# Second layer's projection: units ordered by first halves, second pair staged in the last stacks' blocks, every stack copy issued by SyncE

## What was changed

For the second layer the list of units is new: the first halves of the first two pairs (u = 0 to 3) come ahead of the second half of x, then their second halves, then the third pair. The second pair (u = 2, 3) is staged in the arena, in the blocks of the stacks of heads 10 and 11; these stacks are written only once the second pair's copies have landed. The second pair is now copied by halves of the rows, as the first pair was. All copies of both layers are issued by SyncE. A layer's copies are 24 in the first layer, as before, and 80 in place of 64 in the second. The last pair's shifts also wait for the second pair's copies. The load of the first rows of adj moves behind the first 16 copies.

```diff
+FIRST_UNITS = [("x", k, 0) for k in range(KT)] + [("qk", u, 0) for u in range(2)]
-UNITS = ([("x", k, 0) for k in range(KT)] + [("qk", u, 0) for u in range(2)] + [("v", t, 0) for t in range(2)]
+UNITS = (FIRST_UNITS + [("v", t, 0) for t in range(2)]
          + [("x", k, 1) for k in range(KT)] + [("v", 2, 0)] + [("qk", u, 1) for u in range(2)]
          + [("qk", 2, 0), ("qk", 2, 1), ("v", TPC - 1, 0)] + [("qk", u, c) for u in range(3, QK) for c in range(NC)]
+         + [("v", t, 1) for t in range(TPC, QT)],
+         FIRST_UNITS + [("qk", 2, 0), ("qk", 3, 0), ("v", 0, 0)] + [("x", k, 1) for k in range(KT)] + [("v", 1, 0)]
+         + [("qk", u, 1) for u in range(4)] + [("v", 2, 0), ("qk", 4, 0), ("qk", 4, 1)]
+         + [("v", 3, 0), ("qk", 5, 0), ("qk", 5, 1)]
          + [("v", t, 1) for t in range(TPC, QT)])
...
-HELPED = (5, 12)
+SHIFTS = {("qk", 3, 1): 0, ("qk", 4, 1): 1, ("qk", 5, 1): 2}
 COPIES = ([(u, 1, (0, 1)) for u in range(QK)],
-          [(u, c, (part,)) for c in range(NC) for part in range(2) for u in range(2)]
-          + [(u, 1, (part,)) for u in range(2, QK) for part in range(2)])
+          [(u, 0, (part,)) for part in range(2) for u in range(4)]
+          + [(u, 1, (part,)) for u in range(QK) for part in range(2)])
...
 def halved(layer, m):
 
-    return layer == 1 and m == 0
+    return layer == 1 and m <= 1
...
 def stack_sem(layer, m, is_k):
 
+    if (layer, m) == (1, 1):
+        return 3 + is_k
     return 2 if (layer, m, is_k) == (1, KT - 1, 1) else is_k
...
-        def copy_stacks(eng, b, l, u, chunk, parts, mine):
+        def copy_stacks(eng, b, l, u, chunk, parts):
...
+            if l == 1 and m == KT - 1 and parts == (0,):
+
+                wait_alone(eng, stacked[3 + is_k], b * staged(1, KT - 1, 3 + is_k) + staged(1, 1, 3 + is_k))
+                wait_alone(eng, shifted[is_k], b * KT + 2)
             if parts == (0,):
-                wait_alone(eng, proj_hi, b * 2 * SPLIT + l * SPLIT + splits_through(n - 1))
+                wait_alone(eng, proj_hi, b * 2 * SPLIT + l * SPLIT + splits_through(l, n - 1))
...
@@ staging @@
             if l != 1:
                 return arena[:, pair_col(u % 2, part, u // 2):pair_col(u % 2, part, u // 2) + N]
+            if u // 2 == 1:
+
+                c = stack_col(u % 2, HEADS[1] - 2 + part)
+                return arena[:, c:c + N]
             if u != QK - 1:
                 return stg[:, u % 2, part, :]
...
@@ SyncE @@
-                        first_weights(sp, l, range(4))
-                        sp.wait_ge(x_ready, b * QT + QT)
-                        sp.dma_start(adj_rows(l, 0), adj[b, 0:P, :]).then_inc(adj_in[0], 16)
+                        for u in range(4):
+                            unit_weights(sp, l, u)
+                        sp.dma_start(f32(wv[:]).rearrange("p h k n -> p (h k n)"), d_v[l]).then_inc(wv_in, 16)
                     for u, c, parts in COPIES[l]:
-                        copy_stacks(sp, b, l, u, c, parts, 0)
+                        copy_stacks(sp, b, l, u, c, parts)
+                        if l == 1 and (u, c, parts) == (3, 0, (0,)):
+
+                            sp.wait_ge(x_ready, b * QT + QT)
+                            sp.dma_start(adj_rows(l, 0), adj[b, 0:P, :]).then_inc(adj_in[0], 16)
                         if u + 4 < QK and c == 1 and 1 in parts:
...
                             unit_weights(sp, l, u + 4)
-                        if u == 3 and 1 in parts:
+                        if u == 3 and c == NC - 1 and 1 in parts:
...
@@ GpSimd @@
-                for u, c, parts in COPIES[0]:
-                    copy_stacks(pool, b, 0, u, c, parts, 1)
-
+
+                wait_alone(pool, proj_done, b * 2 * PROJ + done(0, "x", KT - 1, 1))
...
-                for u, c, parts in COPIES[1]:
-                    copy_stacks(pool, b, 1, u, c, parts, 1)
...
@@ ScalarE, hi_unit @@
-                    if l == 1 and c == 0 and 0 < i // 2 and i != QK - 1:
-
-                        wait_stacks(act, b, l, m - 1, is_k)
-                        act.wait_ge(shifted[is_k], b * KT + m)
+                    if l == 1 and c == 0 and i == QK - 2:
+
+                        wait_stacks(act, b, l, 0, is_k)
+                        act.wait_ge(shifted[is_k], b * KT + 1)
...
@@ VectorE, after lo_unit @@
-                        if l == 1 and UNITS[n][0] == "qk" and UNITS[n][2] == 1:
-                            if UNITS[n][1] % 2:
-                                dve.wait_ge(proj_hi, b * 2 * SPLIT + l * SPLIT + splits_through(n))
-                                shift_unit(dve.tensor_copy, UNITS[n][1])
+                        if l == 1 and UNITS[1][n] in SHIFTS:
+                            sm = SHIFTS[UNITS[1][n]]
+                            dve.wait_ge(proj_hi, b * 2 * SPLIT + l * SPLIT + splits_through(l, done(1, "qk", 2 * sm + 1, 1) - 1))
+                            if sm == KT - 1:
+
+                                wait_stacks(dve, b, 1, 1, 1)
+                                dve.wait_ge(shifted[1], b * KT + 2)
+                            shift_unit(dve.tensor_copy, 2 * sm + 1)
```

More of the change, by code:

```diff
@@ L45 @@
 QK = 2 * KT
-UNITS = ([("x", k, 0) for k in range(KT)] + [("qk", u, 0) for u in range(2)] + [("v", t, 0) for t in range(2)]
+FIRST_UNITS = [("x", k, 0) for k in range(KT)] + [("qk", u, 0) for u in range(2)]
+UNITS = (FIRST_UNITS + [("v", t, 0) for t in range(2)]
          + [("x", k, 1) for k in range(KT)] + [("v", 2, 0)] + [("qk", u, 1) for u in range(2)]
          + [("qk", 2, 0), ("qk", 2, 1), ("v", TPC - 1, 0)] + [("qk", u, c) for u in range(3, QK) for c in range(NC)]
+         + [("v", t, 1) for t in range(TPC, QT)],
+         FIRST_UNITS + [("qk", 2, 0), ("qk", 3, 0), ("v", 0, 0)] + [("x", k, 1) for k in range(KT)] + [("v", 1, 0)]
+         + [("qk", u, 1) for u in range(4)] + [("v", 2, 0), ("qk", 4, 0), ("qk", 4, 1)]
+         + [("v", 3, 0), ("qk", 5, 0), ("qk", 5, 1)]
          + [("v", t, 1) for t in range(TPC, QT)])
-PROJ = len(UNITS)
+PROJ = len(UNITS[0])
 SPLIT = PROJ - QT
@@ L71, with done, splits_through @@
 NORM_LAST = (7, 8, 9)
[L74 to L81, removed]
+def done(l, kind, i, c):
+    return UNITS[l].index((kind, i, c)) + 1
+def splits_through(l, n):
+    return sum(kind != "v" for kind, _, _ in UNITS[l % 2][0:n + 1])
 def bank_of(l, n):
@@ L144, in stack_dmas, with staged @@
                     moves.append((j * HD[1], HD[1], part, stack_col(is_k, m * (P // HD[1]) + j), row, c))
-    return [move + (int((i + 1) * HELPED[0] // HELPED[1] > i * HELPED[0] // HELPED[1]),) for i, move in enumerate(moves)]
+    return moves
 def stack_sem(layer, m, is_k):
+    if (layer, m) == (1, 1):
+        return 3 + is_k
     return 2 if (layer, m, is_k) == (1, KT - 1, 1) else is_k
-def staged(layer, m, s, queue):
+def staged(layer, m, s):
     tiles = [(l, i) for l in range(layer + 1) for i in range(KT if l < layer else m + 1)]
-    return 16 * sum(d[-1] == queue for l, i in tiles for w in range(2) if stack_sem(l, i, w) == s
-                    for d in stack_dmas(l, i, w))
+    return 16 * sum(len(stack_dmas(l, i, w)) for l, i in tiles for w in range(2) if stack_sem(l, i, w) == s)
 def gnn_kernel(nc, x, adj, wq0, bq0, wk0, bk0, wv0, bv0, wo, bo, w1, b1, w2, b2, al1, ga1, al2, ga2,
@@ L257, in gnn_kernel @@
         proj_done = sem("proj_done")
-        stacked = [[sem(f"stacked_{w}_{e}") for w in ("q", "k", "last")] for e in ("sync", "gpsimd")]
+        stacked = [sem(f"stacked_{w}") for w in ("q", "k", "last", "mid_q", "mid_k")]
         shifted = [sem("shifted_q"), sem("shifted_k")]
@@ L420, in store_and_next @@
             sp.dma_start(out[b, t * P:(t + 1) * P, :], O[:, t, :]).then_inc(out_done[t], 16)
-        def copy_stacks(eng, b, l, u, chunk, parts, mine):
+        def copy_stacks(eng, b, l, u, chunk, parts):
             m, is_k = u // 2, u % 2
             cols = slice(chunk * CH, (chunk + 1) * CH) if halved(l, m) else slice(0, N)
-            n = done("qk", u, chunk)
+            n = done(l, "qk", u, chunk)
+            if l == 1 and m == KT - 1 and parts == (0,):
+                wait_alone(eng, stacked[3 + is_k], b * staged(1, KT - 1, 3 + is_k) + staged(1, 1, 3 + is_k))
+                wait_alone(eng, shifted[is_k], b * KT + 2)
             if parts == (0,):
-                wait_alone(eng, proj_hi, b * 2 * SPLIT + l * SPLIT + splits_through(n - 1))
+                wait_alone(eng, proj_hi, b * 2 * SPLIT + l * SPLIT + splits_through(l, n - 1))
             else:
                 wait_alone(eng, proj_done, b * 2 * PROJ + l * PROJ + n)
-            for row, n, part, col, at, c, queue in stack_dmas(l, m, is_k):
-                if queue == mine and part in parts and (c == chunk or not halved(l, m)):
+            for row, n, part, col, at, c in stack_dmas(l, m, is_k):
+                if part in parts and (c == chunk or not halved(l, m)):
                     eng.dma_start(f32(arena[at:at + n, col + cols.start:col + cols.stop]),
                                   f32(staging(l, u, part)[row:row + n, cols])
```

(40 more changed lines are left out.)

## The computation

```python
def _L1_gnn_ref(input_graph, adj, Wq, bq, Wk, bk, Wv, bv, beta):
    q = _split_heads(input_graph @ Wq + bq)
    k = _split_heads(input_graph @ Wk + bk)
    v = _split_heads(input_graph @ Wv + bv)
    scores = jnp.einsum('bhqd,bhkd->bhqk', q, k) / jnp.sqrt(jnp.asarray(HD, input_graph.dtype))
    adj_e = adj[:, None, :, :]
    scores = scores + beta * adj_e
    scores = jnp.where(adj_e > 0, scores, jnp.asarray(-9000000000000000.0, scores.dtype))
    probs = jax.nn.softmax(scores, axis=-1)
    out = jnp.einsum('bhqk,bhkd->bhqd', probs, v)
    return out.transpose(0, 2, 1, 3).reshape(input_graph.shape[0], input_graph.shape[1], D)
x = _layernorm(x + _L0_gnn_ref(x, adj, ...), axis=-1)
x = _layernorm(x + _L1_gnn_ref(x, adj, ...), axis=-1)
```

## Baseline

| what | before |
|---|---|
| median of three runs | 4476.5 us |
| the profiled execution: its time, its span | 4480.87 us, 4478.4 us |
| TensorE matmuls busy | 4336.5 us (97%) |
| VectorE, ScalarE, GpSimd busy | 68%, 70%, 27% |
| granted clock over the span | 0.994 |
| fifth batch element, second layer: ScalarE's first high part of q | at 2560.14 us |
| the same: last matmul of the last k unit starts, next v unit starts | 2598.5 us, 2598.80 us |
| the same: first matrix of scores (L1192), score of the ninth head (s = 8) | 2600.36 us, 2618.65 us |
| one q or k unit on TensorE, nine matmuls | 2.05 us |
| one v unit on TensorE | 1.56 us |
| one stack copy issued by SyncE, duration min / median / max | 507 / 590 / 1000 ns |
| one shift of a k unit on VectorE, four copies | 2.78 us |
| DMA engines' mean busy share, 2582 to 2592, 2592 to 2600, 2600 to 2608 us | 0.78, 0.89, 1.06 |

### Profiler output for the unedited kernel

One profiled execution on the slowest core, in us unless ns is written; L12 is line 12 of the kernel. 1 busy time (PEld: TensorE's weight loads), 2 busy tenths in 40 slices (PEclk: granted clock), 3 DMA queues, 4 the chain that ended last, 5 costly groups with the idle time before them and its releaser, 6 DMA issues.

```text
span 4478.4 us, 133217 instructions
## 1 busy us (share of the span) xinstructions
PE 4336.5 (97%) x48414; PEld 3830.7 (86%) x48414; DVE 3051.2 (68%) x5894; ACT 3135.5 (70%) x5898; POOL 1208.4 (27%) x1275
## 2 busy tenths in 40 slices
PE   8999999999999999999999999999999999999998
PEld 7987889878898788887888878888788887888887
DVE  5647966479664896647966488664886648866487
ACT  5837968379673796738967389673886738877388
POOL 5324310243102431034310343112430124301243
PEclk9999999999999999999999999999999999999999
DMA  6513122131220312303123031230311312113121
GB/s 201 177 70 87 46 71 86 51 87 46 71 103 34 94 39 71 123 22 85 49 62 136 16 80 59 55 131 19 78 61 52 131 25 71 62 52 131 34 68 56
DMA packets 106466, 334.99 MB, mean 75 GB/s; under 512 B 20336, under 2 KB 38896, under 8 KB 102384
## 3 DMA queue, kind: packets, MB, share of 16 engines
q1 hardware_dynamic: 91296, 281.67, 19.6%
q0 software_dynamic: 14544, 44.86, 3.9%
HBM read 233.26 MB, written 30.28 MB: 59 GB/s over the span
## 4 chain that ended last, share of the span: by engine, by line
PE 43%; issue 42%; POOL 7%; DVE 3%; ACT 2%; DMA 2%; SPq 1%; POOLq 0%; DVEq 0%; ACTq 0%
PE ps L1282 15%; PE ps L1326 9%; PE ps L1192 8%; PE ps L1133 3%; PE ps L1135 3%; PE ps L1134 3%; POOL stat L557 2%; DMA arena<-stg 1%; POOL O L837 1%; POOL X L822 1%; POOL X L833 1%; POOL stat L555 1%; PE ps L1212 1%; PE ps L1241 1%; ACT arena L444 1%
## 5 line engine op out<-in xcount | busy, mean ns | idle before, releaser
L969 ACT ACTIVATE T<-T,nmax 128x1024 f32<-128x1024 f32 x1264 | 1458.6, 1158 | 84.9 <-DVE nmax L1083 84.9
L1083 DVE CUSTOM_DVE_ANT_0 T<-ps,A 128x1024 f32<-128x1024 f32 x1184 | 1413.0, 1220 | 137.1 <-PE ps L1212 134.7
L961 ACT COPY PT<-ps 128x512 f32<-128x512 f32 x1280 | 745.6, 583 | 201.7 <-PE ps L1241 123.6
L1326 PE MATMUL ps<-PT,V 128*48 128x128 f32 (+1 forms) x20480 | 875.5, 274 | 0.0
L1326 PEld LDWEIGHTS ps<-PT,V 128*48 128x48 f32 (+1 forms) x20480 | 758.6, 115 | 84.8 <-issue 65.1
L1282 PE MATMUL ps<-ident,T 128*128 128x128 f32 x6016 | 795.1, 275 | 4.7 <-ACT PT L961 4.3
L1282 PEld LDWEIGHTS ps<-ident,T 128*128 128x128 f32 x6016 | 690.1, 141 | 120.7 <-issue 39.0
L555 POOL TENSOR_TENSOR stat<-stat,small 128x1 f32<-128x1 f32 x256 | 69.5, 272 | 2348.4 <-ACT V L977 1733.1
L1097 DVE COPY PT<-ps 128x512 f32<-128x512 f32 x832 | 571.6, 687 | 117.5 <-PE ps L1282 109.4
L1192 PE MATMUL ps<-arena 96*128 96x512 f32 x1536 | 552.7, 441 | 23.3 <-DVE nmax L1083 20.8
L1212 PE MATMUL ps<-arena 48*128 48x512 f32 x3072 | 451.4, 414 | 2.5 <-issue 2.5
(11 more groups left out here) (130 smaller groups left out, 7114.0 us busy)
## 6 DMA issues: line engine op xcount, KB each, us to landing
arena<-split_ff SPq DMA_DIRECT2D x96, 768.0 KB, 15.3
A<-in_adj SPq DMA_DIRECT2D x120, 512.0 KB, 3.6
wqk<-split_qk SPq DMA_DIRECT2D x96, 384.0 KB, 4.8
wv<-split_v SPq DMA_DIRECT2D x16, 1152.0 KB, 6.9
arena<-stg SPq DMA_DIRECT2D x120, 128.0 KB, 5.4
X<-in_x SPq DMA_DIRECT2D x72, 192.0 KB, 3.6
out<-O SPq DMA_DIRECT2D x64, 192.0 KB, 1.9
arena<-stg SPq DMA_DIRECT2D x160, 64.0 KB, 3.0
```

The source lines that it names most:

```text
L961: nc.scalar.copy(*pt_half(l, i, 0)).then_inc(pt_evacA, 1)
L969: nc.scalar.activation(t_slot(l, s), t_slot(l, s), ACT.Exp, bias=nmax[:, t, h:h + 1], scale=-1.0, accum_out=rsum[:, t, h:h + 1]).then_inc( ...
L1083: nc.vector.tensor_tensor_reduce(t_slot(l, s).rearrange("p (a n) -> p a n", a=2), ps[:, 2 * (s % 2):2 * (s % 2) + 2, :], adj_rows(l, t).re ...
L1326: mm = pe.matmul(ps[j * vc:j * vc + HD[l], 7, 0:P], V[:, k, v_cols(l, s2 % HEADS[l])], PT[:, pt_slot(s2), k, :], start=(k == 0), stop=(k = ...
```

## Measured

About level: a run takes 0.49% more time than it did.

The changed kernel takes 4497.44 us, the median of five runs (4494.51 to 4500.68), against 4476.12 us for the kernel before beside it: a ratio of 1.0049 with a 95% interval of 1.0038 to 1.0060. It is slower by 21.3 us, or 2.7 us for each of the eight elements.

What follows compares the result with a forecast made beforehand. TensorE was taken to bound the kernel. The new wait for weights would eat the staging's gain, losing 1 to 2 us per element; eight times 1.5 us is 12 us, giving 4488 us, range 4455 to 4515 us.

Steps and rivals of the forecast that it cites:

- The gain of the staging: Second layer's projection: staging the second pair elsewhere removes TensorE's 16.0 us wait; 4 to 6 us per element could be won.
- The queue ahead of the weights: SyncE's queue: 40 copies of 0.58 us, 23.2 us, precede the third pair's weights; TensorE stands about 8 us.
- the closing sentence: Second layer's projection: the new wait for weights eats what the staging gives; each element loses 1 to 2 us.
- another chain: Second pair's last copies issued near 2601, landing 2.9 us later, VectorE's last shift 2.8 us; first scores 2607.3, before 2606.15.
- The other side: Copies go out in 0.51 us or TensorE's queue hides the weights' wait: 3 us per element kept, 4453 us; faster 0.26.

## Review

### Why the prediction was right, and where its sizes were off

The prediction said slower, 4488 us in a range of 4455 to 4515; the kernel took 4497.44 us, 21.3 us over the kernel before, where 12 were forecast.

**The main cause.** One engine, SyncE, issues all 80 stack copies of the second layer's projection, at 0.63 us each in a row for 64 KB as for 128 KB, and the projection is not long enough for that. With the new order and staging kept and the copies shared with GpSimd again, 7 to 5, the kernel took 4452.3 us. With the old order and SyncE alone it took 4497.1 us. With the new order, SyncE alone and the second pair copied whole, 64 copies in place of 80 and the same bytes, it took 4455.0 us. So the order and staging are worth 24.9 us, and the one queue costs 45.1 us in the new order (4497.4 - 4452.3) and 19.8 us in the old. The loss lies in that stretch, and not in the first layer, whose copies SyncE took over too: from ScalarE's first high part in the second layer to VectorE's first row of scores, as a mean of the eight elements, it was 45.7 us before, 50.0 in the changed kernel and 49.0 with the old order and SyncE alone, but 43.1 with the copies shared and 42.6 with the second pair whole. The rest of an element took 508.0 to 510.1 us in all of them, 509.3 before. (Each figure stands beside its own runs of the kernel before, 4476.1 us for the changed kernel and 4477.3 to 4477.8 for the others.)

**The gain of the staging: right in mechanism, not shown in size.** The prediction expected TensorE's wait for a staged unit to go and 4 to 6 us per element to be open to a gain. The wait of 16.0 us did go, and with the copies shared 3.1 us per element came out, with 4.0 us per element of waiting for weights left in it. Whether the rest of the 4 to 6 us lies behind that wait no run shows.

**The queue ahead of the weights: right in mechanism, too small.** The step was that 40 copies of 0.58 us stand ahead of the third pair's weights, so that they leave 24.9 us after ScalarE's first high part, and TensorE stands 8 us. The trace after has 27.9 us and 10.6 us in the element examined, 88.0 us over the eight. The term mis-sized is the time of one issue: the 0.58 us was read from two copies in a row, and eight in a row took 5.0 to 5.6 us, 0.63 to 0.70 each, to which the steps between units add 0.1 to 0.2 us. The trace of the kernel before held this already: the first eleven copies of its long row took 7.2 us, 0.65 each. The weights land 3.5 us after their issue, 0.7 us sooner than forecast.

**Which of the two waits sets the time: the closing sentence was wrong, and the term behind its number was mis-sized.** The prediction closed with "the new wait for weights eats what the staging gives", while its number, first scores 1.2 us later, came from another chain: the second pair's last copies, their landing, VectorE's last shift. In the changed kernel both chains end almost together, and removing the wait for weights alone gains little; the copies' chain is the one that is left when the weights are early. Times here count from ScalarE's first high part in the element. In three kernels with SyncE alone and 80 copies, VectorE's first row of scores came 4.8 us after the last issue of the second pair's copies: 4.81 us in the changed kernel, 4.82 with the third pair's weights loaded through GpSimd, 4.79 with the weights ahead of half of these copies. The last issue itself was at 43.2 us with the weights on GpSimd, at 44.75 in the changed kernel and at 47.0 with the weights ahead, and the times go with it: 4490.2, 4497.4 and 4511.6 us. (As means of the eight elements the last issue was at 43.7, 45.0 and 46.5 us and the first row of scores at 48.5, 50.0 and 51.3.) With the weights on GpSimd TensorE's wait of 88.0 us was gone and the time fell by 7.3 us only. That the two chains end so close is seen in the changed kernel's shift, which waits only 0.51 us for its copies in the element examined, so TensorE's list of waits shows the wait for weights alone. The forecast had the last issue at 40.9 us, 3.9 us too early, nearly all of it by issues taken as too short, and 6.3 us from there to the first scores, where it is 4.8, as the copies land sooner; together 2.4 us, which is what parts the 1.2 us forecast from the 3.55 us measured in that element. The two errors partly cancel, and that is luck.

**Not in the sum: the clock after a stall.** Behind TensorE's 10.6 us of idleness the granted clock is 0.50 for four microseconds, and nine matmuls take 4.0 us (2604.04 to 2608.04) where they take 2.05 at full clock. So the third pair's first unit ends about 2 us later. Most of this is no new cost: in the same element of the kernel before, behind a wait of 3.5 us for a staged unit, the granted clock fell too, and nine matmuls took 3.55 us (2592.97 to 2596.52). Over the span TensorE was busy for 49.4 us at the lower level in the changed kernel and for 41.4 before; its busy time as a whole even fell, from 4336.5 to 4326.6 us, and its idle time grew from 141.9 to 171.5 us, so this kernel's loss is idle time. With the old order and SyncE alone it is otherwise: busy for 86.8 us at the lower level, with 4.6 us more idle time only and 12.0 us more busy time for the same matmuls. There most of what one long queue costs shows as matmuls at the lower clock. Why the clock falls so much more in that order was not isolated.

**The other side.** The strongest way to a faster kernel was put at copies of 0.51 us, 4453 us in all. The trace after shows that no row of copies runs at that rate, and the other condition, that TensorE's queue hides the wait for weights, was not met either (10.6 us of idleness). Nearly the same time came about in other ways, with copies shared (4452.3 us) and with fewer copies (4455.0 us); that the figures are so near is chance.

The Trainium skill, in "DMA: Bandwidth & Descriptors", section "Issuing engines are not separate DMA queues", says that issuing from several engines at once saves only the sequencer's time to initiate a DMA, "which is usually small relative to the DMA itself". The first half agrees with these runs. The second does not hold here: 0.63 us of issue is about a third of the 2.0 us from issue to landing of a 64 KB copy, and with 80 such issues per element the kernel was 45.1 us faster when GpSimd took 5 of every 12.

### What to carry to other kernels

Count the DMAs that one engine issues in a stretch, multiply by the time of an issue taken from a long unbroken row (0.63 to 0.69 us on SyncE here), and lay the sum beside the stretch. All 80 issues are over 50 us; 64 of them had to be out before the first scores and took, with three other loads between them, 44.0 us (2573.48 to 2617.45), where the whole way from the first high part to the first scores was 46 us before. To cut a copy in two so that it can start earlier doubles its issues: with one queue and the copies behind the weights that cost 56.7 us here. Whole copies with one queue (4455.0 us) did as well as half copies with two (4452.3 us, with a 95% interval of the ratio that overlaps); whole copies with two queues were not run. The longest wait in the list of the busiest engine need not be the one that binds: follow each queue to its last consumer before crediting the removal of a wait.

### What the runs showed of the hardware that was not expected

SyncE's time per copy hardly depends on the size: 0.63 us for 64 KB and 0.63 to 0.69 us for 128 KB in a row, with the DMA engines moving 100 and 212 GB/s. In the old order a copy of 64 KB landed 2.0 us after its issue with SyncE alone and 2.9 us with GpSimd issuing beside it. In the new order it was 2.0 us against 2.4 to 3.2 us, and the shared form was still 45.1 us faster.

Putting copies that are ready behind others that are not stops the queue: with the same 80 copies in another order, SyncE stood still for 1.9 us in one element and the second pair's copies left 2.3 us later than in the changed kernel.
